# Gated cross-attention and quantized feed-forward block: the residual add of the last eight slots moved to VectorE

## The edit

In slots 59 to 65 the projection of slot s - 3 is added to acc by one VectorE operation, `add_o`, which reads ps_o, multiplies by the gate and adds acc. Before, ScalarE scaled ps_o into a buffer `share` and GpSimd added it. The very last of the eight, slot 63's, was already added by `add_o`. In VectorE's list the operation stands after `norm2_apply`, `norm2_lo` and `p_rest`, and before `moments2_of` and `normalise`. The buffer and its semaphore are gone.

```diff
@@ gpsimd
-                def add_share(s):
-                    b = s % B
-                    pool.wait_ge(share_scaled, s - TAIL + 1)
-                    nc.gpsimd.tensor_tensor(acc[:, b, :], acc[:, b, :], share[:], ALU.add).then_inc(acc_done, 1)
                 def slot(s):
                     if runs(s - 1) and s - 1 >= SHIFT:
                         p_rest(s - 1)
                     if runs(s - 2):
                         a_rest(s - 2)
-                    if TAIL <= s - 3 < SLOTS - 1:
-                        add_share(s - 3)
@@ scalar
-                def scale_share(s):
-                    act.wait_ge(o_done, s + 1)
-                    act.wait_ge(acc_done, s)
-                    nc.scalar.activation(share[:], ps_o[:], ACT.Copy, scale=tgates[:, 0:1]).then_inc(share_scaled, 1)
                 def slot(s):
...
-                    if TAIL <= s - 3 < SLOTS - 1:
-                        scale_share(s - 3)
@@ vector
-                    if runs(s - 3) and s - 3 < TAIL:
+                    if runs(s - 3) and s - 3 < SLOTS - 1:
                         add_o(s - 3)
```

More of the change, by code:

```diff
@@ L122, in flamingo_block @@
         k_sin = sb("k_sin", [P, HALF * T], F32)
-        share = sb("share", [P, C], F32)
         stats = sb("stats", [P, B, 6], F32)
@@ L234, in flamingo_block @@
         a_rounded, a_split, o_done, acc_done = sem("a_rounded"), sem("a_split"), sem("o_done"), sem("acc_done")
-        share_scaled = sem("share_scaled")
         ld_nib, ld_q, ld_zs = sem("ld_nib"), [sem("ld_q0"), sem("ld_q1")], [sem("ld_zs0"), sem("ld_zs1")]
```

## What the kernel has to compute

```python
# x: 8 x 128 x 512, ctx: 8 x 128 x 512; 32 query heads, 8 key/value heads, head size 128
x = x + tanh(g_xattn) * attention(layernorm(x), ctx, ctx, mask, Wq, Wk, Wv, Wo)
x = x + tanh(g_ffn) * ffn(layernorm(x), gate, up, down)   # 4-bit weights, inner size 1376

def attention(query, key, value, mask, Wq, Wk, Wv, Wo):
    q, k, v = rope(query @ Wq), rope(key @ Wk), value @ Wv
    logits = 30 * tanh(einsum(q, k) * 0.0884 / 30)
    weights = softmax(where(mask, logits, -1e30))
    return einsum(weights, v) @ Wo

def ffn(x, ...):
    gate, up = x @ dequant(gate), x @ dequant(up)
    return (gate * sigmoid(gate) * up @ dequant(down)).astype(float16)
```

## Baseline

| | |
|---|---|
| time before, median of 3 runs | 774.27 us (773.15 to 774.89) |
| profiled execution, its time | 772.95 us |
| profiled execution, its span | 771.1 us |
| TensorE (PE) busy | 727.8 us, 94% |
| VectorE (DVE) busy | 602.1 us, 78% |
| ScalarE (ACT) busy | 430.2 us, 56% |
| GpSimd (POOL) busy | 509.8 us, 66% |

### Its profile

The page is one execution under the profiler, slowest core; times in us unless marked ns, Lnnn a source line. Parts: engine busy times, 40 slices in busy tenths (PEclk is TensorE's granted clock), DMA queues, the critical chain, the costliest instruction groups (busy, mean ns, idle before and its releaser), DMA issues. The chain is left out here.

```text
span 771.1 us, 11053 instructions
## 1 busy us (share of the span) xinstructions
PE 727.8 (94%) x3394; PEld 602.3 (78%) x3394; DVE 602.1 (78%) x924; ACT 430.2 (56%) x777; POOL 509.8 (66%) x386
## 2 busy tenths in 40 slices
PE   3989999999999999999999999999669689999998
PEld 3868888888888888888888888888546578888786
DVE  6688798878879887987888788888877678778521
ACT  4686666665666666566666656565543345555420
POOL 5577778776677877667777766775796376656400
PEclk9999999999999999999999999999999899999999
DMA  9421012001201200120120002003220234432011
GB/s 278 102 80 42 1 42 96 14 1 40 85 1 41 96 15 1 31 93 1 42 95 15 1 28 96 1 0 84 48 65 0 66 89 96 116 97 41 1 69 41
DMA packets 70621, 41.53 MB, mean 54 GB/s; under 512 B 23242, under 2 KB 63050, under 8 KB 70570
## 3 DMA queue, kind: packets, MB, share of 16 engines
q1 hardware_dynamic: 70570, 40.90, 18.6%
HBM read 38.77 MB, written 2.11 MB: 53 GB/s over the span
## 5 line engine op out<-in xcount | busy, mean ns | idle before, releaser
L583 POOL TENSOR_TENSOR aT_lo<-attn,aT_hi 128x512 fp32r<-128x512 f32 x64 | 83.1, 1298 | 94.5 <-ACT aT_hi L802 94.5
L55 PE MATMUL ps_o<-wo_hi,aT_hi 128*128 128x512 f32 x256 | 102.2, 399 | 1.8 <-POOL acc L589 1.6
L55 PE MATMUL bank_q<-xT_hi,wq_hi 128*128 128x512 f32 x256 | 100.2, 391 | 2.4 <-DVE qT_lo L964 2.4
L57 PE MATMUL ps_o<-wo_hi,aT_lo 128*128 128x512 f32 x256 | 100.6, 393 | 0.0
L56 PE MATMUL ps_o<-wo_lo,aT_hi 128*128 128x512 f32 x256 | 100.4, 392 | 0.0
L683 ACT CAST qT_hi<-bank_q 128x512 fp32r<-128x512 f32 x64 | 37.6, 587 | 112.4 <-DVE bank_q L958 112.4
L57 PE MATMUL bank_q<-xT_hi,wq_lo 128*128 128x512 f32 x256 | 99.9, 390 | 0.0
L56 PE MATMUL bank_q<-xT_lo,wq_hi 128*128 128x512 f32 x256 | 99.9, 390 | 0.0
L511 POOL TENSOR_TENSOR q_sin<-q_sin,q_tab 128x512 f32<-128x512 f32 x64 | 83.3, 1301 | 19.0 <-ACT q_sin L676 17.2
L503 POOL TENSOR_TENSOR probs<-probs,keepT 128x512 f32<-128x512 f32 x64 | 83.0, 1297 | 9.4 <-ACT probs L812 9.3
L950 DVE TENSOR_TENSOR bank_q<-bank_q,q_tab 128x512 f32<-128x512 f32 x64 | 44.7, 699 | 35.0 <-ACT q_sin L676 34.9
(11 more groups left out here) (217 smaller groups left out, 2075.9 us busy)
## 6 DMA issues: line engine op xcount, KB each, us to landing
wq_raw<-in_Wq SPq DMA_DIRECT2D x32, 256.0 KB, 2.8
wo_raw<-in_Wo SPq DMA_DIRECT2D x8, 1024.0 KB, 5.2
packed<-in_gate_q SPq DMA_DIRECT2D x40, 64.0 KB, 2.3
packed<-in_up_q SPq DMA_DIRECT2D x40, 64.0 KB, 2.3
packed<-in_down_q SPq DMA_DIRECT2D x10, 256.0 KB, 3.2
acc<-in_x SPq DMA_DIRECT2D x8, 256.0 KB, 5.2
cT_raw<-in_ctx SPq DMA_DIRECT2D x8, 256.0 KB, 5.7
wk_raw<-in_Wk SPq DMA_DIRECT2D x8, 256.0 KB, 2.6
```

The costliest lines, as they stand in the source:

```text
L55: nc.tensor.matmul(out, w_hi, m_hi, start=first, stop=False)
L57: return nc.tensor.matmul(out, w_lo, m_hi, start=False, stop=last)
L583: nc.gpsimd.tensor_tensor(aT_lo[:], attn[:], aT_hi[:].bitcast(F32), ALU.subtract).then_inc(a_split, 1)
```

## Measured

The edit hardly moved the run time (-0.4%).

| | before | after |
|---|---|---|
| time, median of 5 runs | 774.27 us (772.33 to 774.89) | 771.38 us (769.51 to 773.69) |
| ratio after / before | | 0.996, 95% interval 0.9941 to 0.9978 |
| profiled execution, its time | 772.95 us | 773.69 us |
| profiled execution, its span | 771.1 us | 771.9 us |

The account below looks back on a forecast made before the run. No engine was taken as full: a chain passing between VectorE and GpSimd bounds the last eight attention slots, with TensorE waiting for its end. 2.3 - 0.4 + 1 = 2.9 us gained gave 771.4 us, range 769.5 to 773.3.

Parts of the forecast that it names:

- The slot with the longest wait: In the last eight attention slots' clearest case, statistics begin 2.28 us sooner with the add on VectorE, row sums likewise.
- The sum over four waits: VectorE's four stalls for GpSimd's add before the statistics: 5.3 minus 4 x 0.74 is 2.3 us gained.
- The other three adds: First falls into VectorE's idle time; last two come after or beside TensorE's own work, costing perhaps 0.4 us together.
- GpSimd's mask and low halves sooner: They start up to 1.31 us earlier in each slot, worth about 1 us where TensorE waits for them.
- The other side: VectorE already limits later slots; seven times 0.74 us against one 3 us stall: 2.2 us slower, 776.4 us; slower chance 0.07.

## Review

### Why the prediction was right in its outcome and wrong in two of its terms

**The main cause.** The kernel became faster by 0.4% because VectorE no longer waits for GpSimd's add ahead of the statistics of the second norm. Before, four such waits took 5.3 us together, the longest 3.02 us; after, none is left, and seven operations of 0.74 us stand in their place, partly in time that was idle. The last slots got 2.05 us shorter (58.14 to 56.09 us), of which the two intervals around the first two of these waits hold 0.49 and 2.32 us (an interval runs from one statistics to the next). With ScalarE's scaling and GpSimd's add both kept as work that nobody reads, so that neither queue was shorter, these two intervals measured 8.04 and 8.29 us, against 8.04 and 8.28 us after the change and 8.53 and 10.60 us before it. The times go the same way: the five kernels without any of the four waits took 0.996 to 0.9985 of the time before, the one that kept the longest of them 0.9998.

**The slot with the longest wait.** The prediction said that its statistics would come 2.28 us sooner. The interval fell from 10.60 to 8.28 us, 2.32 us. Right. It also said that the row sums for which TensorE waited next would come sooner by as much: TensorE's wait of 1.29 us there is gone, and its product of the row sums began 2.21 us sooner, counted from the start of the tail. The later and longer wait for row sums stayed, 3.45 us before and 3.51 us after.

**The sum over four waits, 5.3 minus 4 x 0.74 = 2.3 us.** The four intervals moved by -0.49, -2.32, -0.27 and +0.99 us, 2.09 us in all. The total is near, but the way to it isn't. By the sum the four waits (1.16, 3.02, 0.58 and 0.56 us) were worth 0.42, 2.28, -0.16 and -0.18 us. The third interval did better because an unpacking operation of VectorE took 1.01 in place of 1.68 us, and the fourth did worse because another took 1.73 in place of 0.86 us, when it met the whole of a GpSimd operation. Neither was foreseen, and that they nearly cancel is luck. Nor can the terms be taken one by one, since a removed wait comes back at the next point where VectorE needs an add from GpSimd: with only the add of the longest wait moved, the next statistics waited 3.11 us and the tail gained 0.48 us. And with the other six moved and that one left, the kernel took 0.9998 of the time before. So the longest wait and the one behind it had to go together.

**The other three adds, 0.4 us lost.** The first was said to fall into idle time of VectorE, and did: VectorE's wait there fell from 1.86 to 1.20 us. The last two were to cost 0.4 us, and this term failed: their intervals changed by +0.28, -0.22 and -0.03 us, so within the tail they cost nothing. With these two and the first left on GpSimd, and the four waited-for adds moved, the time was 0.9968 of before, against 0.996 with all seven; the intervals of the two overlap.

**GpSimd's mask and low halves sooner, 1 us gained.** This is the larger term that failed. With an add of the same size kept in GpSimd's list, though nobody read its result, the tail was 56.35 us, 0.26 us longer than without it, and the time still 0.9972 of before. The low half p_lo for which TensorE waited longest (3.1 us before, 2.3 us after) did begin 0.47 us sooner, counted from the start of the tail, but it began just as early with GpSimd's add kept. So this matches the 0.49 us that VectorE had won in the interval before, and GpSimd's shorter queue added nothing to it. GpSimd's late steps are not late for the length of its queue alone. Before the change it sat idle for 2.73 us until VectorE had unpacked w_full, in the slot of the longest wait, and only then went on to the steps ahead of its add. With one add moved it sat idle for 2.32 us ahead of p_lo, until ScalarE had rounded p_hi, in the very slot whose add kept VectorE waiting 3.11 us.

**The number.** 771.4 us was predicted and 771.38 us measured, but the closeness is partly luck. The steps gave 2.9 us where the tail of the profiled execution shows 2.05 us, and the interval of the ratio (1.7 to 4.6 us) holds both. What lies outside the tail moved too: the part ahead of it took 1.82 us more and the part behind it 1.03 us more, with a granted clock of 0.91 of full speed in 40 to 60 us (before 1.00) and 0.51 in 600 to 610 us (before 0.66). The loss behind the tail, which the prediction did not have, is likely to belong to the change: in all four kernels with the seven adds on VectorE that part took 171.31 to 172.05 us, and in the four with at least one left on GpSimd 170.47 to 170.87 us. From the start of the tail to the end the two profiled executions differ by only 1.02 us, the medians by 2.89 us: the execution profiled before was 1.32 us faster than its median, the one after 2.31 us slower. So the tail and its cause are measured, but how they add up to the medians is not shown.

**The other side, 776.4 us.** It was said that VectorE is already the limit in the later slots, that the projection now waits behind its norm work, and that seven more operations would add up against the one long wait won back. VectorE is indeed the limit: after the change it was busy for 9.86 of the ten us from 570 on, and from the start of the tail to 586 us it waited for no other engine. But TensorE's waits for the add ahead of a projection fell from three, 1.6 us in all, to one of 0.5 us, and the seven operations mostly took the place of waits or of idle time. With six adds moved and the longest wait left the tail did not grow (57.95 for 58.14 us) and the time stayed at 0.9998. There the first interval won 0.49 us, and the third to the fifth grew by 0.42 us together. What this side had wrong is that only the one long wait would be won back.

### What to carry to other kernels

Where one engine waits for another at the same point in several rounds, look at what the late operation stands behind in its engine's list, and remove the waits that follow each other together: removing the longest alone shortened the tail by 0.48 us, removing all four by 3.46 us (58.14 to 54.68 us) or, with three more adds moved, by 2.05 us. The last two figures hold some luck in which operations of VectorE met one of GpSimd: one lost 0.87 us by it with all seven moved, and another won 0.67 us with either number. An operation that only joins two chains belongs on the engine that needs its result next, even where that engine is the busier one, if it takes the place of a wait of that engine. Move the operations that were waited for and leave the others: here four moved gave the shortest tail, and only with all seven moved was 1 us lost behind it. Don't add the shortening of the other engine's queue to the gain unless its rows show that it runs without idle time there.

### What the hardware showed that I had not expected

Which of VectorE and GpSimd starts first decided which one of them was slowed. The unpacking operation (128 x 512, both inputs in SBUF) took 0.68 us when it started 0.23 us ahead of GpSimd's up_lo, and 1.73 us when it started 0.10 us behind it; up_lo took 1.60 us in the first case and 1.28 us in the second. A shift of 0.33 us between the two starts was so worth 1.05 us to VectorE. The Trainium skill's page "SBUF — State Buffer", section "Who interferes with whom", says that a VectorE instruction with two SBUF inputs contends with a GpSimd instruction that reads SBUF, and "Issue order, not op shape, decides who blocks." Both hold in these traces.

The moved add reads one input from a PSUM bank and one from SBUF, and was never slowed, although GpSimd worked beside it in most slots; the instructions on acc after the change (count, ns minimum/median/maximum):

```profile
L1135 DVE SCALAR_TENSOR_TENSOR acc<-ps_o,tgates,acc x64: 735/739/746, 70.3 to 597.7; 128x512 f32<-128x512 f32 x64
...
L1095 DVE TENSOR_SCALAR xn2t<-acc,moments,rstd x8: 540/1235/2331, 551.5 to 600.3; 128x512 f32<-128x512 f32 x8
```

xn2t, which reads and writes SBUF alone, varies from 540 to 2331 ns for the same size. Those at 583.56 and 589.43 us took 0.54 and 0.55 us while GpSimd was idle; the one at 596.33 us took 1.48 us beside a GpSimd operation that ran from 596.25 to 597.52 us. For a busy engine the operations that suffer beside GpSimd are thus as much worth looking at as their number.
